# Third pair's y ahead of the first convolution, first pair's z and out in float32r passes, and the weight rests split between GpSimd and DVE

## What was changed

The third pair's x is loaded into the space of `wk0` and its y is made in the first step, between the mixing products and the second pair's scores; its mixed matrix comes by DMA from on-chip memory. The first pair's z and out become three float32r passes each. The rounding of `a` moves from ScalarE to GpSimd, its rest is made by DVE (columns 0 to 263) and GpSimd (columns 264 to 527). The first pair's convolution output is split into `c_hi` and `c_lo` by halves, `b_hi` and `b_lo` are made earlier in the steps, the loads of `b` come in two groups, and three of the second pair's eight regrouping DMAs go to ScalarE's queue.

```diff
+        x_third = wk0[:].rearrange("p f s k -> p (f s k)").rearrange("p (h d) -> p h d", h=H)
...
 SyncE
-                    for g in range(G):
+                    for g in range(1 if is_second(pair) and j else G):
...
+            sp.wait_ge(wk_step, 2)
+            sp.wait_ge(x_in[0], 16)
+            sp.dma_start(x_third.rearrange("p h d -> p (h d)"), x[2 * P:3 * P, :]).then_inc(x_in[0], 16)
             sp.wait_ge(zeros, 1)
             sp.wait_ge(agg_rdy[0], 2)
             agg_pair(0, wt_sb, wt_in)
             agg_store(0, agg_t)
+            for j in range(2):
+                sp.dma_start(wt_sb[0][j * S:(j + 1) * S, j * S:(j + 1) * S],
+                             agg_sb[0][4 + j:P:B, :]).then_inc(wt_in[0], 16)
...
-                    sp.wait_ge(scratch_out[0], CH * 16)
-                    load_weights(nxt, 0)
-                    load_pair(nxt)
-                    load_bias(nxt, 0)
...
 GpSimd
+            def a_round(i):
+                pool.wait_ge(a_in[i], 16)
+                nc.gpsimd.tensor_copy(a_hi[:, qs], a_raw[:, qs]).then_inc(a_hi_rdy, 1)
+            def a_low(i):
+                nc.gpsimd.tensor_tensor(a_lo[:, qs, ZW:], a_raw[:, qs, ZW:], a_hi[:, qs, ZW:].bitcast(F32),
+                                        ALU.subtract).then_inc(a_lo_pool, 1)
...
-                if a is not None:
+                if a is not None and not is_third(a):
                     bind_k(a)
                 if is_first(a):
                     x_round(1)
                     x_rest_second()
+                    for i in range(PIECES):
+                        a_round(i)
+                if is_second(a):
+                    pool.wait_ge(c_step, 3)
+                    pool.wait_ge(a_hi_rdy, PIECES)
+                    for i in range(PIECES):
+                        a_low(i)
+                    bind_k((1, 0))
...
 ScalarE
+            def conv_high_first():
+                act.wait_ge(c_rdy, 1)
+                nc.scalar.activation(c_hi[:, :, 0:S], c_sb[:, :, 0:S], ACT.Copy).then_inc(chi0_rdy, 1)
...
+                if is_first(f):
+                    regroup_rest(c)
...
-                if is_first(c):
-                    a_high(0)
-                    a_high(1)
                 if is_first(f):
-                    a_high(3)
+                    b_load(2)
+                    b_load(3)
+                    b_high(0)
+                    b_high(1)
                 if a is not None:
                     m_out(a)
...
                 if is_first(c):
-                    for i in range(PIECES):
-                        b_load(i)
-                    a_high(2)
+                    conv_high_first()
+                    b_load(0)
+                    b_load(1)
...
+                if is_first(f):
+                    b_high(2)
+                    b_high(3)
                 if c is not None and not is_first(c):
                     conv_high(c)
-                if is_first(f):
-                    for i in range(PIECES):
-                        b_high(i)
...
 DVE
-                nc.vector.tensor_tensor(a_lo[:, qs], a_raw[:, qs], a_hi[:, qs].bitcast(F32),
+                nc.vector.tensor_tensor(a_lo[:, qs, 0:ZW], a_raw[:, qs, 0:ZW], a_hi[:, qs, 0:ZW].bitcast(F32),
...
+                if is_first(pair) and j == 1:
+                    nc.vector.tensor_tensor(
+                        c_hi[:, :, S:P].rearrange("p r (g o) -> p r g o", g=G),
+                        ps_c[1][:].rearrange("p (g r o) -> p r g o", g=G, r=Q),
+                        bias.unsqueeze(1).to_broadcast([P, Q, G, GC]), ALU.add).then_inc(chi1_rdy, 1)
...
                 if is_first(f):
-                    a_low(0)
-                    a_low(1)
+                    for i in range(PIECES):
+                        a_low(i)
...
                 if a is not None:
                     masked(a)
+                if is_second(a):
+                    y_out((1, 0))
                 if c is not None:
                     conv_out(c, 0)
...
+                if is_first(c):
+                    conv_low_first(0)
                 if c is not None:
                     conv_out(c, 1)
-                if is_second(f):
-                    b_low(2)
-                    b_low(3)
+                if is_first(c):
+                    conv_low_first(1)
+                if is_first(f):
+                    b_low(0)
+                    b_low(1)
...
-                    attn_out(a)
+                    attn_out(a, range(2))
                 if is_first(f):
-                    a_low(2)
-                    a_low(3)
+                    b_low(2)
+                    b_low(3)
+                if a is not None:
+                    attn_out(a, range(2, H))
                 if f is not None:
                     final(f, 0)
-                if is_first(f):
-                    b_low(0)
-                    b_low(1)
...
 TensorE
             def z_first(part):
-                pe.wait_ge(c_rdy, 2)
+                pe.wait_ge(chi0_rdy, 1)
+                pe.wait_ge(chi1_rdy, 1)
+                pe.wait_ge(a_hi_rdy, PIECES)
...
                 for q in range(Q):
-                    pe.wait_ge(a_in[q * PIECES // Q], 16)
-                    last = nc.tensor.matmul(z_banks((0, 0))[part][:, 0:ZW], c_sb[:, q, :], a_raw[:, q, cols],
-                                            start=(q == 0), stop=(q == Q - 1))
+                    nc.tensor.matmul(bank, c_hi[:, q, :], a_hi[:, q, cols], start=(q == 0), stop=False)
+                if part == 0:
+                    query_turn((0, 0))
+                pe.wait_ge(clo0_rdy, 2)
+                for q in range(Q):
+                    nc.tensor.matmul(bank, c_lo[:, q, :], a_hi[:, q, cols], start=False, stop=False)
+                if part == 0:
+                    route_product((0, 0))
+                for q in range(Q):
+                    pe.wait_ge((a_lo_rdy, a_lo_pool)[part], q * PIECES // Q + 1)
+                    last = nc.tensor.matmul(bank, c_hi[:, q, :], a_lo[:, q, cols], start=False, stop=(q == Q - 1))
...
-            def out_first(j):
+            def out_first():
                 pe.wait_ge(zhi_rdy, 1)
                 for k in range(NT):
+                    pe.wait_ge(b_hi_rdy, k + 1)
+                    for j in range(2): (zt_hi, b_hi)
+                pe.wait_ge(zlo_rdy, 1)
+                for k in range(NT):
+                    for j in range(2): (zt_lo, b_hi)
+                for k in range(NT):
+                    pe.wait_ge(b_lo_rdy, k + 1)
+                    for j in range(2): (zt_hi, b_lo)
...
-                if a is not None and not is_second(a):
-                    y_product(a, f if is_first(f) else None)
+                if a is not None and not is_second(a) and not is_third(a):
+                    y_product(a)
...
                 if is_first(a):
                     agg(1, 0)
+                    y_product((0, 1))
                     agg(1, 1)
-                    y_product((0, 1))
-                if is_second(f):
-                    pe.wait_ge(b_hi_rdy, PIECES)
+                    y_product((1, 0))
```

More of the change, by code:

```diff
@@ L220, in adaln_attn_ffn_kernel @@
         a_lo_rdy = sem("a_lo_rdy")
+        a_lo_pool = sem("a_lo_pool")
+        chi0_rdy = sem("chi0_rdy")
+        chi1_rdy = sem("chi1_rdy")
+        clo0_rdy = sem("clo0_rdy")
         b_hi_rdy = sem("b_hi_rdy")
@@ L279, in is_second, with is_third, x_of @@
             return pair is not None and isinstance(pair[0], int) and number(pair) == 1
+        def is_third(pair):
+            return pair is not None and isinstance(pair[0], int) and number(pair) == 2
+        def x_of(pair):
+            return x_third if is_third(pair) else x_sb[pair[1]]
         def is_last(pair):
@@ L359, in agg_pair @@
             def agg_pair(form, dst, done):
-                for b in range(2, 4):
+                for b in range(2 + (form == 0), 4):
                     lo = (b % 2) * S
@@ L520, in x_low @@
                 wait(pool, ax_mm, n * 2 - 2)
[L521 removed]
+                nc.gpsimd.tensor_tensor(x_lo[par][:], x_of(pair)[:], x_hi[par][:].bitcast(F32),
                                         ALU.subtract).then_inc(xlo_rdy, 1)
@@ L613, in x_high @@
                 wait(act, xlo_rdy, n - 1)
-                nc.scalar.activation(x_hi[par][:], x_sb[par][:], ACT.Copy).then_inc(xhi_rdy, 1)
+                nc.scalar.activation(x_hi[par][:], x_of(pair)[:], ACT.Copy).then_inc(xhi_rdy, 1)
             def bind_k_last_head(pair):
@@ L631, in bias_rows, with bias_load, regroup_rest @@
                 act.dma_start(bias_d, bias_sb[:].rearrange("b k s -> b (k s)")).then_inc(bias_out, 16)
[L633 to L637, removed]
+            def bias_load(n, k):
+                act.dma_start(bias_bc[n % 2][:, :, k, :],
+                              bias_d[2 * n:2 * n + 2, k * S:(k + 1) * S].rearrange("(a b) s -> a b s", a=1)
+                              .to_broadcast([P, 2, S])).then_inc((bias_in, cbias_in)[k][n % 2], 16)
+            def regroup_rest(pair):
```

(50 more changed lines are left out.)

44 lines of the change are left out of this document (24 added, 20 removed).

## The computation

```python
x = x + attn(cond(x, cond_128), bv_q, bv_k, bv_v)             # x: (32, 64, 1024)
x = x + ffn(conv(x, cond_128, fside), A_w, B_w, Wq_w, keys)

# cond: a small MLP gives 8 mixing weights per batch element; they mix 8 matrices of 64x64 and 8 biases
out = einsum('boi,bih->boh', agg_w, x) + agg_b[:, :, None]    # y below
# attn: 4 heads; Q, K, V are x times a sign vector of the head
scores = einsum('bthd,bshd->bhts', Q, K) * scale
attn = where(causal, sigmoid(scores * 4), 0); out = einsum('bhts,bshd->bthd', attn, V)
# conv: 9 taps along 1024, 4 groups of 16 channels, plus a context term and a bias
# ffn: a router takes 16 of 64 experts of rank 8
q = x @ Wq.T; gate = softmax of the top 16 of q @ keys.T
z = x @ A_w.T; out = (z * gate) @ B_w.T * 2.0                 # z: 512 columns, out: 1024 columns
```

## Where the time went without the edit

| quantity | value |
|---|---|
| median of 3 runs | 358.08 us (358.08 to 358.83) |
| profiled execution, its own time | 358.55 us |
| its span in the profile | 356.8 us |
| PE busy | 346.9 us (97%) |
| DVE busy | 232.2 us (65%) |
| POOL busy | 109.0 us (31%) |
| ACT busy | 84.9 us (24%) |
| granted TensorE clock | 1.0 throughout |
| chain that ended last | PE 89%, DVE 4%, DMA 4% |
| PE busy in the window 0 to 12, 12 to 24, 24 to 36, 36 to 48, 48 to 60 us | 9.40, 10.88, 10.59, 10.68, 12.00 us |

### Its profile

One profiled execution on the slowest core, in us unless ns is written; L12 is line 12 of the kernel. 1 busy time (PEld: TensorE's weight loads), 2 busy tenths in 40 slices (PEclk: granted clock), 3 DMA queues, 4 the chain that ended last, 5 costly groups with the idle time before them and its releaser, 6 DMA issues.

```text
span 356.8 us, 8034 instructions
## 1 busy us (share of the span) xinstructions
PE 346.9 (97%) x2803; PEld 318.9 (89%) x2803; DVE 232.2 (65%) x635; ACT 84.9 (24%) x171; POOL 109.0 (31%) x83
## 2 busy tenths in 40 slices
PE   7979899999999999999999999999999999999996
PEld 6768777989899998989999898999999899999895
DVE  5867879876567485656748565674856566583542
ACT  5334352221304022130403122130302213030210
POOL 4330421334241312424231342424033242411110
PEclk9999999999999999999999999999999999999999
DMA  6955822514252341424233251524325142502202
GB/s 223 362 157 195 256 73 71 115 65 85 89 105 78 90 101 68 86 82 98 72 100 91 70 105 61 100 70 106 87 74 123 37 102 68 111 7 79 41 29 89
DMA packets 41343, 35.86 MB, mean 101 GB/s; under 512 B 16424, under 2 KB 33392, under 8 KB 41328
## 3 DMA queue, kind: packets, MB, share of 16 engines
q1 hardware_dynamic: 38592, 30.41, 33.0%
q10 hardware_dynamic: 2736, 5.26, 4.2%
HBM read 17.68 MB, written 9.46 MB: 76 GB/s over the span
## 4 chain that ended last, share of the span: by engine, by line
PE 89%; DVE 4%; DMA 4%; issue 1%; ACT 1%; SPq 0%; ACTq 0%; POOL 0%; DVEq 0%; POOLq 0%
PE ps_c L1222 16%; PE ps_z L1277 8%; PE ps_z L1278 8%; PE ps_z L1286 7%; PE ps_y L1159 7%; PE ps_z L1345 7%; PE ps_z L1344 7%; PE ps_z L1349 7%; PE ps_y L1205 6%; PE ps_s L1181 4%; DMA xg<-x_sb 4%; PE ps_z L1260 2%; PE ps_t L1294 2%; PE ps_s L1192 2%; DVE r_sb L991 1%
## 5 line engine op out<-in xcount | busy, mean ns | idle before, releaser
L527 POOL TENSOR_TENSOR c_lo<-c_sb,c_hi 128x1024 fp32r<-128x1024 f32 x15 | 36.9, 2460 | 126.7 <-ACT c_hi L693 126.7
L1222 PE MATMUL ps_c<-toep_sb,xg 128*128 128x128 f32 x512 | 64.2, 278 | 1.6 <-DMA xg<-x_sb 1.6
L1222 PEld LDWEIGHTS ps_c<-toep_sb,xg 128*128 128x128 f32 x512 | 59.8, 191 | 2.9 <-DMA xg<-x_sb 1.9
L503 POOL TENSOR_TENSOR kT<-yT,qk 128x512 f32<-128x512 f32 (+1 forms) x32 | 31.8, 1014 | 97.4 <-DVE yT L835 97.4
L1277 PE MATMUL ps_z<-a_hi,c_hi 128*128 128x264 f32 x224 | 60.2, 300 | 0.0
L1278 PE MATMUL ps_z<-a_lo,c_hi 128*128 128x264 f32 x224 | 56.9, 284 | 0.0
L1014 DVE TENSOR_TENSOR o_sb<-ps_z,x_sb 128x512 f32<-128x512 f32 x31 | 21.4, 690 | 49.3 <-PE ps_z L1349 46.9
L1278 PEld LDWEIGHTS ps_z<-a_lo,c_hi 128*128 128x128 f32 x224 | 42.3, 189 | 0.0
L1277 PEld LDWEIGHTS ps_z<-a_hi,c_hi 128*128 128x128 f32 x224 | 42.2, 188 | 0.0
L1344 PE MATMUL ps_z<-b_hi,zt_hi 128*128 128x512 f32 x108 | 42.2, 390 | 0.0
L1345 PE MATMUL ps_z<-b_lo,zt_hi 128*128 128x512 f32 x108 | 42.1, 390 | 0.0
(11 more groups left out here) (188 smaller groups left out, 565.8 us busy)
## 6 DMA issues: line engine op xcount, KB each, us to landing
x_sb<-in_x SPq DMA_DIRECT2D x16, 512.0 KB, 3.4
xg<-x_sb SPq DMA_DIRECT2D x124, 64.5 KB, 2.5
out<-o_sb SPq DMA_DIRECT2D x31, 256.0 KB, 2.0
a_raw<-in_a_t ACTq DMA_DIRECT2D x4, 528.0 KB, 6.1
b_raw<-in_b_t ACTq DMA_DIRECT2D x4, 512.0 KB, 9.8
bias_bc<-bias_d SPq DMA_DIRECT2D x28, 64.0 KB, 3.4
wk<-in_pair_w SPq DMA_DIRECT2D x2, 256.0 KB, 4.5
toep_sb<-in_toep ACTq DMA_DIRECT2D x1, 512.0 KB, 3.9
```

Source lines behind the costliest of these rows:

```text
L503: return nc.gpsimd.tensor_tensor(kT[:, tiles], yT[:, tiles], qk[:, tiles].unsqueeze(2).to_broadcast([P, count, P]), ALU.mult)
L527: nc.gpsimd.tensor_tensor(c_lo[:], c_sb[:], c_hi[:].bitcast(F32), ALU.subtract).then_inc(clo_rdy, 1)
L1222: last = nc.tensor.matmul(ps_c[j][:, g * P:(g + 1) * P], xg[:, j, g, k:k + M], toep_sb[:, g, k, :], start=(k == 0), stop=(k == 1))
```

## Timing with the edit

New time over old: 1.0072, so slower.

The changed kernel takes 361.3 us (median of 4 runs, 360.96 to 361.92) against 358.45 us before (median of 4 runs, the fourth of them 359.04 us): ratio 1.0072, 95% interval 1.0048 to 1.0095. It is slower by 2.9 us, where 355.3 us was forecast. The profiled execution took 360.96 us with a span of 359.2 us.

What follows compares the result with a forecast made beforehand. TensorE, busy 97% of the span, was taken to bound the kernel. Gains of 1.8 (third y), 1.3 (z) and 1.4 us (out), together 4.5, less 1.1 and 0.6, gave 2.8 us net: 355.3 us, range 353.5 to 358.0 us.

Steps and rivals of the forecast that it cites:

- What bounds the kernel: Whole kernel: TensorE bounds it, busy 97% of the span; nothing to gain from the fifth step, change acts in first 60 us.
- The third y falls into idle time and is nearly free: Ahead of the second pair's scores: the third y's 1.8 us of TensorE falls into 1.9 us idle, so mostly free.
- Fewer passes for out: First out on TensorE: 24 passes at 0.23 us take 5.4 to 5.5 us instead of 6.9, 1.4 us less.
- Fewer passes for z: First z on TensorE: 48 passes at 0.12 us take 5.8 us instead of 7.1, 1.3 us less.
- I subtract 1.1 for z's start, 0.6 for the waits: Costs set against 4.5 us of gains: first z starts 1.1 us later through DVE's order, waits add 0.6 us.
- DVE's work for the split: DVE, ahead of the first z: splitting the first convolution's output into hi and lo adds 1.9 us.
- The way in which I saw the kernel getting slower: Second pair's x1 2.6 us later, second convolution 2.6 us later, out returns 1.4 us: 359.3 us; chance of slower 0.13.
- a regrouping DMA of 8.94 us: Second pair's regrouping, slower case: still takes 8.94 us behind the late x1; main forecast had it shorter by its later start.

Runs made afterwards that it cites:

- z raw, y back: Changed kernel with the third pair's y back in the third step and the first pair's z a float32 product again: 359.25 us, ratio 1.0020.
- z raw: Changed kernel with the first pair's z alone a float32 product again, its c_hi and c_lo gone, third y still early: 358.57 us, ratio 1.0014.
- y back: Changed kernel with the third pair's y, its output on DVE and its k on GpSimd back in the third step: 360.56 us, ratio 1.0055.

## Afterwards

### Why the prediction was wrong

**The sum, term by term.** The prediction let the first z start 1.1 us later, shortened the stretch of z by 3.1 us (1.8 for the third y that leaves it, 1.3 for cheaper passes), added 0.6 us for waits, nothing for the clock, and took 1.4 us off for out: 2.8 us less. In the two traces the same terms are 2.90 us later, 1.58 us shorter, 1.33 us longer, 1.50 us longer and 1.35 us shorter: 2.8 us more. Of these terms only that of out was right.

**What bounds the kernel: right.** TensorE is busy 290.0 of the 290 us from 60 to 350 us, and all that changed lies in the first 60 us.

**The third y falls into idle time and is nearly free, worth 1.8 us: wrong.** It left the stretch of z 1.8 us shorter, as forecast, but cost as much in its new place. There was idle time, 0.62 and 1.26 us, but not when the y could run: it started at 25.24 us after a wait of its own of 1.04 us, and the second pair's scores, which stand behind it, moved from 25.13 to 27.21 us. In the profiles of four kernels that are the same up to there the wait was longer still, 1.48 to 2.74 us. The DMA of its matrix is issued last in its queue, at 21.77 to 22.9 us, and the load of its x lands near 21.6 us; that the matrix is what it waits for is inferred, the trace does not name it. With this y alone put back the kernel took 360.56 us against 361.3, no difference beyond the intervals.

**Fewer passes for out, 6.9 us to 5.4 to 5.5 us: right.** 5.51 us (54.24 to 59.75), 1.35 us less.

**Fewer passes for z, 1.3 us less of TensorE: wrong once its waits are counted.** 48 passes at 0.12 us are 5.8 us, but TensorE took 7.76 us from the first pass to the next group: it waited 0.73 us for c_lo and about 0.5 us for the last a_lo. As a float32 product, in the kernel with the first pair's z alone put back, z took 7.55 us. Nothing was saved.

**The step that failed most: "I subtract 1.1 for z's start, 0.6 for the waits".** Measured were 2.90 us for z's start (32.30 to 35.20) and, further on, a new wait of 2.56 us with a price of its own. DVE's work for the split, two c_lo passes and one c_hi, was put at 1.9 us and took 3.4 us, because GpSimd ran beside it: the first c_lo took 1.42 us beside GpSimd's a_lo passes (0.72 us with those left out), the second 1.29 us beside the third pair's k on GpSimd, which the early y had put there (0.69 us with the y put back). The split stands in front of the second pair's attention output. That pair's x1, its x plus the attention's output, came 4.9 us later (39.99 instead of 35.09): 2.1 us of this went when the first z was put back as a float32 product (37.91), and 2.8 us stayed, as the attention's output still started 1.65 us later and the addition to x took 1.2 us longer beside GpSimd. Behind x1, in the order of DVE, stand the router and the third pair's attnT, and behind its regrouping, in SyncE's queue, the DMA of `wn_sb`, the third pair's mixed weights; the last two I had not followed. AttnT and the DMA released the third pair's product together, at 48.65 instead of 46.00 us. With GpSimd's x_lo moved behind attnT, so that attnT took 0.41 instead of 2.00 us, the time stayed at 361.47 us, and in the profile the DMA came last.

**The main cause of the loss is the split of the first z.** With the first pair's z alone as a float32 product again the kernel took 358.57 us, 2.7 us less than the changed kernel and level with 358.51 us for the kernel before on the same chip. In its profile x1 ended at 37.91 us, the product with `wn_sb` started at 46.58 us, and the clock did not fall; in five of its ten executions the mean clock was 0.995 all the same. At that mean clock it took 359.33 us and the changed kernel 361.21 us, so about 1.9 of the 2.7 us do not hang on the clock. That the loss runs through x1, attnT and the DMA of `wn_sb` is read from the traces; no run moved x1 alone. This explains the loss against the kernel before; why the 1.35 us of out do not show as a gain with z put back is left open below.

**The clock was left out of the sum.** Behind the wait of 2.56 us it was granted at 0.50, and the stretch up to out took 5.59 instead of 4.09 us, 1.50 us, as much as the passes of out had saved. With idle matmuls put into that wait the same stretch took 4.09 us at clock 1.00 and the kernel 360.11 us; eight of its ten executions had a mean clock of 1.00, against none of the changed kernel's four. The time of 360.11 us is 1.2 us less than 361.3 us, but its interval still overlaps that of the changed kernel. The page "TensorE: Matmul & The Clock Gate" of the Trainium skill, Part 1, says that a throttled clock is the default state and that activity releases the throttle; the trace agrees, with 0.50 just behind the wait and 1.00 again from 52.7 us.

**The way in which I saw the kernel getting slower was half right.** It let the second pair's x1 come 2.6 us later (it was 4.9) and the kernel take 359.3 us. But it let the loss come through a regrouping DMA of 8.94 us. That was quicker in the changed kernel: the second convolution started at 44.04 us without a wait, against 44.11. The loss came one product later.

**What stays open.** How much GpSimd's passes over a cost by themselves. With the rounding back on ScalarE the kernel took 361.43 us, with GpSimd's a_lo left out as well 361.25 us, and with the third y back besides 361.68 us; DVE's instructions did get short each time, but in the profiles TensorE still waited: for the early y, or for a bias whose DMA now stood behind ScalarE's rounding. Nor do the runs say why out in three passes with the moved rests (z raw, y back, 359.25 us) does not beat the kernel before by its 1.35 us; its trace shows 2.0 us of waiting for the second pair's k and 1.0 us for its matrix in place of 1.26 and 0.62. No run puts back the passes of out, the loads of `b` or the regrouping DMAs on ScalarE's queue alone, so what each of them is worth in time is not shown. Nor do the runs show why the clock falls in some executions of one kernel and not in others.

### What to carry to other kernels

Before a product is split into cheaper passes, put the work that makes the split into the order of the engine that does it, and follow everything behind it to the next wait of the bottleneck, through DMA queues too: here 3.4 us of DVE work moved x1 by 2.1 us, on top of 2.8 us that other parts of the change had cost it, to save TensorE passes whose time it then spent waiting. Idle time of the bottleneck engine can take moved work only if its inputs have landed by then. Where two releasers end within some tenths of each other, taking one away shows nothing; look for what both hang on. Before a wait in one profile is explained, see how much it varies in profiles of kernels that are the same up to it.

### What the runs showed of the hardware

A wait of TensorE of 2.56 us cost 1.50 us more behind it, through the granted clock. The place of the low clock moved from run to run: inside z, behind waits of 0.91 and 0.74 us, with two a_lo passes moved; in the first convolution, behind waits of 1.61 and 0.98 us, with y back; nowhere in the profile with z raw, though it has a wait of 1.94 us. The same kernel goes both ways: of twenty executions of the kernel before, on the chip where z raw was measured, fifteen had a mean clock of 1.00 and a median of 358.16 us, and five 0.995 and 358.96 us.

DVE instructions with both inputs in SBUF were held up beside GpSimd passes. attnT (128x256) took 0.41 us with x_lo moved behind it and 2.00 us beside x_lo, which ran to 48.22 us:

```profile
45.87 2.35 POOL L550 TENSOR_TENSOR x_lo<-wk,x_hi 128x1024 fp32r<-128x1024 f32 x1 [7.88 <-DVE gate L956]
```

The third y's output, which reads PSUM and SBUF, took 1.28 us beside GpSimd's a_lo, and 1.28 us with those passes left out. The page "SBUF — State Buffer" of the Trainium skill, in "SBUF: two separate sides", calls the port pair that the two engines share an exclusive lock, held for a whole instruction, also against DVE operations with two SBUF inputs; the traces agree, as attnT ended 0.28 us after x_lo.
